# A kernel of cross-attention and switched experts: output bias added group by group, sums inverted behind the first row maximum, 36 warm products

**Profiler page.** One profiled execution on the slowest core, in us unless ns is written; L12 is line 12 of the kernel. 1 busy time (PEld: TensorE's weight loads), 2 busy tenths in 40 slices (PEclk: granted clock), 3 DMA queues, 4 the chain that ended last, 5 costly groups with the idle time before them and its releaser, 6 DMA issues.

```text
span 511.2 us, 8126 instructions
## 1 busy us (share of the span) xinstructions
PE 465.8 (91%) x2997; PEld 314.7 (62%) x2998; DVE 217.2 (42%) x607; ACT 141.5 (28%) x203; POOL 190.7 (37%) x336
## 2 busy tenths in 40 slices
PE   6999669999999989796946999999999999999995
PEld 3543313535353525251723889989989999899894
DVE  5876746676665656553541331131131131313211
ACT  1135125454646454546100211011020010201100
POOL 5745924266868160617274231111111110221212
PEclk9999759999999999999867999999999999999999
DMA  7999613633344342424115161060060250625000
GB/s 190 315 209 188 217 57 101 227 111 102 115 137 146 106 153 89 156 75 152 42 41 165 43 209 47 21 230 28 17 230 21 58 193 22 232 73 179 18 22 12
DMA packets 49950, 60.66 MB, mean 119 GB/s; under 512 B 4802, under 2 KB 40617, under 8 KB 49904
## 3 DMA queue, kind: packets, MB, share of 16 engines
q1 hardware_dynamic: 42224, 47.49, 31.4%
q0 software_dynamic: 3456, 7.35, 4.1%
q10 hardware_dynamic: 4224, 5.21, 3.3%
HBM read 31.79 MB, written 26.62 MB: 114 GB/s over the span
## 4 chain that ended last, share of the span: by engine, by line
PE 75%; DVE 8%; DMA 7%; issue 3%; SPq 3%; POOL 3%; ACT 0%; ACTq 0%; POOLq 0%; DVEq 0%
PE tps L1718 11%; PE wk L1728 11%; PE tps L1738 10%; PE wk L1746 10%; PE nat L1416 7%; PE wk L1349 5%; PE wk L1474 4%; PE wk L1526 4%; DMA strips<-shared 4%; PE tps L1441 4%; DVE max_nat L951 2%; SPq L438 2%; DVE rowmax L939 2%; PE tps L1438 1%; PE wk L1333 1%
## 5 line engine op out<-in xcount | busy, mean ns | idle before, releaser
L667 POOL DMA_INDIRECT out_x<-attn_mem,dest x40 | 39.0, 975 | 185.9 <-DVE attn_mem L1260 183.1
L707 ACT ACTIVATE shared<-tps,mask_key 77x1024 f32<-77x1024 f32 x64 | 67.5, 1104 | 30.6 <-PE tps L1441 30.6
L939 DVE TENSOR_REDUCE rowmax<-nat 128x8 f32<-128x616 f32 x58 | 46.2, 797 | 47.9 <-PE nat L1416 47.9
L1718 PE MATMUL tps<-shared,w_sb 128*128 128x256 f32 x256 | 59.3, 392 | 0.8 <-ACT shared L810 0.8
L1728 PE MATMUL wk<-w_sb,shared 128*128 128x256 f32 x256 | 57.7, 379 | 0.0
L1738 PEld LDWEIGHTS tps<-shared,w_sb 128*128 128x128 f32 x480 | 56.0, 192 | 0.8
L1738 PE MATMUL tps<-shared,w_sb 128*128 128x128 f32 x480 | 56.0, 275 | 0.0
L1718 PEld LDWEIGHTS tps<-shared,w_sb 128*128 128x128 f32 x256 | 50.3, 197 | 8.8 <-issue 1.5
L1746 PE MATMUL wk<-w_sb,shared 128*128 128x256 f32 x240 | 54.3, 379 | 0.0
L1728 PEld LDWEIGHTS wk<-w_sb,shared 128*128 128x128 f32 x256 | 48.0, 190 | 6.2
L1416 PE MATMUL nat<-kblk,qT 64*128 64x308 f32 x232 | 45.7, 467 | 6.0 <-DVE rowmax L939 5.6
(11 more groups left out here) (195 smaller groups left out, 564.4 us busy)
## 6 DMA issues: line engine op xcount, KB each, us to landing
w_sb<-in_w SPq DMA_DIRECT2D x12, 1024.0 KB, 8.5
strips<-shared SPq DMA_DIRECT2D x28, 256.0 KB, 3.7
slot_rows<-zeros SPq DMA_DIRECT2D x1, 5340.0 KB, 33.3
x_sb<-slot_rows SPq DMA_DIRECT2D x7, 667.5 KB, 4.4
x_sb<-in_x SPq DMA_DIRECT2D x8, 512.0 KB, 8.6
w_sb<-in_w ACTq DMA_DIRECT2D x4, 1024.0 KB, 8.0
out_x<-base SPq DMA_DIRECT2D x8, 512.0 KB, 4.2
attn_mem<-strips SPq DMA_DIRECT2D x28, 128.0 KB
```

Source lines behind the costliest of these rows:

```text
L667: pool.indirect_dma_start(out_rows, bass.IndirectOffsetOnAxis(ap=dest[n % 2][:, c:c + 1], axis=0), y_sb[n % 2][:, c, :], None, bounds_chec ...
L707: act.activation(probsT[0:SK, r % 2, 2 * i:2 * i + 2, :], tps[0:SK, 2 * i:2 * i + 2, :], ACT.Exp, bias=mask_key[:, g // GPB:g // GPB + 1]) ...
L939: dve.tensor_reduce(rowmax[:, j, :, m, :], nat_heads(g, k), AX.X, ALU.max).then_inc(rowmax_ready, 1)
L1718: last = pe.matmul(tps[:, quarter, f * two:(f + 1) * two], w1_sb[n % 2][:, k, at * P:(at + 1) * P], tT_slots[n % 2][:, k, 0:two], start=(k ...
```

**Timings so far.**

| what | value |
|---|---|
| time, median of 3 runs | 512.61 us (508.87 to 514.69) |
| profiled execution, its own time | 512.97 us |
| its span, first to last instruction | 511.2 us |
| TensorE busy | 465.8 us (91%), mean granted clock 0.961 |
| VectorE / ScalarE / GpSimd busy | 217.2 / 141.5 / 190.7 us |
| chain of work that ended last | TensorE 75%, VectorE 8%, DMA 7%, SyncE's queue 3%, GpSimd 3% |

**Reference program.**

```python
# 1: cross-attention, 16 heads of 16, masked keys left out
q = layernorm(x) @ Wq.T + bq;  k = ctx @ Wk.T + bk;  v = ctx @ Wv.T + bv
probs = softmax(q k^T / 4)                  # over 77 keys, per head
x = x + (probs v) @ Wo.T + bo
# 2: switched experts, 8 of them, at most 640 tokens each
t = layernorm(x)
p = softmax(t @ Wr);  e = argmax(p)         # one expert per token
kept = (position of the token among those of its expert) < 640
y = relu(t @ W1[e]) @ W2[e] * max(p)        # tokens not kept: y = t
x = x + y
```

**Change tried.** Three things. `KEEP_WARM` goes from 24 to 36. On GpSimd, period c adds the output bias to group c (before: groups 0 to 3 at the end of period 0, then group c + 3 in periods 1 to 4); in period 0 each of the four additions waits for a score product (`nat_ps`), and group 7's stands at the end of period 6. On VectorE, `invert_sums(r)` moves from the place ahead of `place(o)` to the one behind `row_maxima(n, 0)`.

```diff
--- before.py
+++ after.py
@@ -50,7 +50,7 @@
 PIECES = 3
 WARM = 14
 FILL = 6
-KEEP_WARM = 24
+KEEP_WARM = 36
 EARLY = 4
 COUNTS_AHEAD = 3
 LAST = NG - 1
@@ -530,10 +530,14 @@
                                               ALU.subtract, ALU.mult)
                 last.then_inc(xn_ready, 1)
 
-            def add_output_bias(g):
+            def add_output_bias(g, n=None):
 
                 wait(pool, xn_ready, g + 1)
+                if g == 0:
+                    pool.wait_ge(w_attn_loaded, 16 * ATTN_W_LOADS)
                 for j in range(TPG):
+                    if has(n):
+                        wait(pool, nat_ps, 2 * TPG * n + j + 3)
                     last = pool.tensor_tensor(x_sb[:, group(g, j, 1), :], x_sb[:, group(g, j, 1), :], bo_sb[:, None, :], ALU.add)
                 last.then_inc(xb_ready, 1)
 
@@ -623,21 +627,19 @@
                     first_rstd(2)
                 if l == 3:
                     first_rstd(3)
-                if c in range(1, NG - EARLY + 1):
-                    add_output_bias(c + EARLY - 1)
-                if c is not None and has(m):
-                    first_rstd(m)
+                if has(c):
+                    add_output_bias(c, n if c == 0 else None)
+                    if has(m):
+                        first_rstd(m)
                 if has(o):
                     if o == 0:
 
                         pool.wait_ge(slots_zeroed, 16)
                     dispatch(o)
-                if c is not None and has(m):
+                if has(c) and has(m):
                     first_norm(m)
-                if c == 0:
-                    pool.wait_ge(w_attn_loaded, 16 * ATTN_W_LOADS)
-                    for g in range(EARLY):
-                        add_output_bias(g)
+                if c == LAST - 1:
+                    add_output_bias(LAST)
 
             pipeline(step)
             second_rstd(LAST - 2)
@@ -1111,14 +1113,13 @@
                 if has(c):
                     if has(o):
                         masked_positions(o)
-                    if has(r):
-                        invert_sums(r)
-                    if has(o):
                         place(o)
                     if c == 0:
                         first_norm(2)
                         first_moments(3)
                     row_maxima(n, 0)
+                    if has(r):
+                        invert_sums(r)
                     if c == 0:
                         copy_u(1)
                         copy_xnT(2)
```

**After the run.** New time over old: 0.9893, so faster.

| | kernel before | changed kernel |
|---|---|---|
| time, median of 20 runs | 511.29 us | 506.33 us (501.60 to 511.01) |
| ratio to the kernel before | | 0.9893 [0.987, 0.9917] |
| profiled execution, its own time | 512.97 us | 504.69 us |
| its span | 511.2 us | 503.0 us |
| mean granted clock of TensorE | 0.961 | 0.980 |

The change makes the kernel 1.1% faster, about 5.5 us by the ratio. The forecast was 10.5 us. A median here is of all executions of a kernel; a ratio uses only those within 1.5% of the fastest of each kernel. The two profiled executions lie 8.3 us apart, more than the medians: the one of before took 1.7 us more than the median of its kernel, the one of after 1.6 us less. What follows takes these two apart with that in mind.

A forecast was written before the change was run, and what follows sets the result against it. TensorE's chain was taken as the bound, held by one VectorE cast, with SyncE's in-order queue behind it. 512.97 - 7.5 (queue) - 3.0 (warm products) - 0.36 (profiled execution above median) = 502.1 us; range 496.5 to 508.0, forecast's own 499.6 to 505.6.

The forecast's parts named there:

- The stall: End of period 0: GpSimd's additions hold VectorE's cast, so TensorE's transposes start at 68.25 instead of 60.27; gain 7.98 us.
- The normalisation over the cast: GpSimd's one-tensor normalisation of group 4 now covers the cast at 58.17; cost taken as 0, at most 3.6 us.
- Rival 3: GpSimd's normalisation holds the cast until 61.8, TensorE restarts at 62.7, and the time is 503 to 505 us; chance 0.07.
- rival 4: The stall moves to another VectorE operation, or period 1's hold costs as much; 508.6 us, within 1%; chance 0.08.
- The clock behind the stall: From the maxima's transposes to the query products' end, mostly full instead of half clock: gain 2.7 us, bounds 0 and 3.4.
- The queue as the second bound: SyncE's in-order strip and broadcast queue limits TensorE's 12.7 us gain to 7.5 us, with 4 and 10 as ends.
- The late reciprocal: Behind the row maximum, the reciprocal's result comes 1.8 us later, delaying SyncE's broadcasts; charged about once.
- Rival 5: SyncE waits for the late reciprocal in all six periods, 10.8 us, and warm products lose 3.3; 524 us; chance 0.03.
- TensorE's side alone: Without SyncE's limit, TensorE in the attention would gain 7.98 + 2.7 + 2.0 = 12.7 us.
- Rival 2: SyncE's queue does not bind, so TensorE's 12.7 us come through in full; 496.9 us; chance 0.12.
- The warm products: Twelve more products before expert 0 cut TensorE's idle time from 4.3 to 1.7 us and keep its clock; gain 3.0 us.
- rival 1: TensorE's clock is lost before expert 0 despite the twelve added products; 505.1 us; chance 0.20.

The follow-up runs named there:

- The run with one-tensor additions: The kernel before, with each of the 32 GpSimd additions replaced by one reading a single tensor, same place and count: 506.30 us, ratio 0.9885.
- The run with the weights late: The changed kernel, with ScalarE loading expert 1's weights behind the last group's logits instead of in period 1: 503.17 us, ratio 0.9820.
- the later fetch: The changed kernel, with SyncE's fetch of each strip issued one strip later: 493.18 us, ratio 0.9648 to the kernel before.
- the inversion in its old place: The changed kernel with each strip fetched one strip later and the inversion back ahead of the placing: 496.18 us, ratio 0.9687.

**Why the prediction was right, and where its size was not.**

**The stall (7.98 us): right.** TensorE restarts 8.7 us earlier. The additional 0.7 us come from the six products ahead of it, which ran at full clock in this execution. One reading behind it was wrong: the line's cast took 9.27 us once, but 0.69 us another time (28.46), under the last of six two-tensor operations of GpSimd; that is the same hold, caught near the end of its row.

**The normalisation over the cast, taken at nothing: nearly right.** It ran from 56.47 to 61.31 and the cast at 58.02 took 0.26 us. The next cast took 0.38 us and the last piece 0.52, so the four instructions of the splitting lasted 1.5 us instead of 0.9, and TensorE waited 0.31 us. The run with one-tensor additions shows that the short cast is no accident. Rival 3 is out. So is rival 4: no cast in the changed kernel took more than 0.70 us. What the Trainium skill, SBUF — State Buffer, section "SBUF: two separate sides", says, one whole instruction and whatever GpSimd runs, does not hold here in either part: the old hold lasted 13 instructions and not one, and GpSimd's operations with one input tensor delayed a cast by 0.2 us at most.

**The clock behind the stall (2.7 us): gained, then in part given back.** Period 1's first 4.4 us ran at full clock. (By the earlier trace rows that work took 4.5 us, from 96.84, and not 4.4; nothing hangs on it.) The wait of 2.54 us that I had named for ScalarE's copy came, and the scores behind it, at 73.42, took 1.79 us instead of 1.03; with the two groups of products behind them some 1.6 us were lost to the low clock.

**The queue as the second bound: right, and its term mis-sized.** This is the step that failed. "I take 7.5 us": the queue let through 3.3 us in the profiled execution, less than the lower end of 4 us, and by the prediction's own sign ("a last broadcast later than 230", it came at 230.17) the sum was wrong. By the steps of that sum: the start of the first broadcasts, 72.4, was 70.49, 1.9 us better, since the third strip's fetch, said not to move, went out at 64.90 instead of 66.64. "5 x 25.3 = 126.3" was 134.4, 8.1 us worse. (Period 1 took 28.1 us already in the earlier trace rows, 74.69 to 102.82, where the prediction calls every period about 25.5.) The last period, 26.8, was 25.3. Of the 8.1 us, 4.7 are period 1's 30.0 us, the weights' load on the third strip, which I hadn't looked for: I had taken the periods of the kernel before as fixed, while the load's place among them moves with ScalarE. The other 3.4 us are the mean of 19.1 and 21.2 us, too low for periods 3 to 5, which lasted 26.8, 26.2 and 26.6 us. The run with the weights late, at 224.47, lies 1.0 us from the sum's 225.5, in part by luck: its first broadcasts were 1.2 us early, periods 1 to 5 took 1.7 us more than the sum has and period 6 1.5 us less. By the prediction's estimate of 2.6 us a strip, from the Trainium skill, DMA: Bandwidth & Descriptors, section "Anatomy of one DMA", the queue would not have been a bound here; strips landed in 3.8 us in the middle in the changed kernel and in 2.9 with the later fetch.

**The late reciprocal, "1.8 us about once": not seen** in the changed kernel. The sums landed later than the row maximum was done (99.11 in period 1), so the reciprocal waited for them and not for its new place, and it was done before the fourth strip was fetched. Rival 5 is out for the same reason. Its mechanism exists, though: where the queue was faster SyncE did wait for the reciprocals, 3.0 us with the weights late and 13.1 us, in six periods, with the later fetch (2.9 with the inversion in its old place).

**TensorE's side alone, 12.7 us and 3.0 more: right**, once the queue was out of the way. The change gave 15 us then. Rival 2 had the mechanism wrong (the queue does bind); its price, 15.7 us, is about what the change is worth without that bound.

**The warm products (3.0 us): right as a mean**, 2.4 to 2.8 us by two comparisons, 2.9 in the profile. That the clock is kept was partly luck: it was in three of the seven profiled executions with 36 products, those of the changed kernel and of the warm products alone among them, and rival 1 happened in the other four. The prediction had the products begin at low clock, but took the moment at which it rises from one execution.

**The sum.** 10.5 us were forecast, 5.5 measured. Between the two profiled executions the queue gave 4.2 us less than its term, the tail of the attention 1.8 us more (the sum has no term for it), and the products what was forecast. The medians lie closer together than these two executions: of the changed kernel's 20 executions, the eight with a mean granted clock of 0.979 or more took 501.6 to 505.8 us, the other twelve 504.6 to 511.0, and where those lost their clock no profile shows.

The range held by luck. The forecast's own, 499.6 to 505.6, does not hold 506.33; the one given, up to 508.0, does, because it was stretched past rivals 1 and 3 by "a bit". Of these rival 3 did not happen, and rival 1 in some executions only.

**What to carry to other kernels.**

Before you count what a stall gives back, find the in-order queue behind it: sum its issues and the landings that it waits for over one period, and compare that with the period of the engine that you speed up. Then list the transfers that other engines issue and ask where they will lie when those engines run ahead. The queue here, which waited for each strip's landing before it issued anything else, was mended by one step of delay between store and fetch. That was worth 2.4% on the changed kernel, more than twice the change that brought it to light, and 0.6% on the kernel before: two bounds that hide one another are worth more taken away together (3.5%) than one by one (1.1% and 0.6%).

**What the runs showed of the hardware.**

- VectorE's cast to bfloat16 was held for 9.27 us by a row of two-tensor additions of 0.69 us on GpSimd and got in only when the row ended; a row of twenty one-tensor operations held the first cast not at all (0.20 us) and the second by 0.2 us. In period 2 of the kernel before, two operations on 128x4 elements took 0.69 and 0.65 us under such additions, so others do get in between two of them. What makes the difference wasn't tried.
- TensorE's granted clock fell from full speed to half after an idle time of 2.54 us in period 1 and stayed up after one of 2.57 in period 2 of the same execution, so the length of the idle time alone doesn't decide it:

```profile
101.92 1.06 PE L1475 MATMUL wk<-shared,v_ones 77*32 77x512 f32 x8 [2.57 <-ACT shared L709]
102.92 0.41 PE L1439 MATMUL tps<-maxT,minus_piece 32*77 32x512 bf16 x4
103.17 1.03 PE L1442 MATMUL tps<-qT,kblk 32*77 32x512 f32 x8
```

- In three profiled executions with 36 products TensorE's clock was kept over idle times of 1.50, 1.77 and 2.05 us before the experts, and lost in four over 2.61 to 3.55 us.
- A strip of 256 KB landed after 2.1 to 2.3 us where no fetch of a strip had gone out for 4.6 to 6.5 us (76.42 in the changed kernel, 99.50 and 126.00 in the kernel before), after some 4 us behind the fetch of the one before, and after 8.2 and 8.5 us where ScalarE's queue had issued 2 MB of weights 2.0 and 2.5 us before it.
